# Four-layer graph network: a quarter of the last two node normalisations done in the graph layers, and the layers' bias as a one-row product on TensorE

## The diff under test

In the node stage the last two of a chunk's eight rows per partition leave out LND and LNE: VectorE and ScalarE handle six rows there, and the store to `tables[4]` carries six. This holds for 48 of the 49 chunks. The two rows are worked off in the graph layers instead, in twelve units of four chunks (4 x 2 = eight rows per partition): five units in the first layer, one every ninth chunk, five in the second, two in the third. A unit reads the rows of `x2` back (`tables[3]`), does both normalisations and the final one, and stores to `tables[4]` and to `out`. The read-back chunks `y` shrink to six rows.

In the graph layers, the bias `bs` times the root of the degree was added to the node's own rows by VectorE, four 128x128 instructions in each chunk, before TensorE turned them. Now TensorE writes it into PSUM itself, by a product of one row of `bs` with one row of roots (a new table `root_row`, made in the stage of scans), and four products with the identity add the own rows to it. These write their columns in edge order (every fourth column), so that the sum behind the scan reads `agg` straight, and the next layer's weight loads read `hT` with a stride.

In the diff, cut here, a unit's later steps (second normalisation, `bias3`, the final one, on VectorE at t - 6, 8, 10 and 12 and on ScalarE between them) follow the form of the steps shown.

```diff
+NODE_ROWS = 6
+LATE_UNIT = 4
+N_LATE = N_CH // LATE_UNIT * LATE_UNIT
...
+        def kept(c):
+            return NODE_ROWS if c < N_LATE else 2 * SUB
...
-                def apply(n, to, of, r, b, h, ready):
-                    for j in range(4):
-                        k = 4 * h + j
+                def apply(n, to, of, r, b, h, ready, rows=2 * SUB):
+                    for k in range(4 * h, min(4 * h + 4, rows)):
...
+                            apply(LNE, x3_b[q % 2], lambda k: s_b[q % 2][:, k * D:(k + 1) * D], r, b, h, "x3", kept(q))
...
-                        V.tensor_tensor(wide_rows(s_b[cw2 % 2][:]), wide_rows(x2_b[cw2 % 3][:]), row_of_all(beta2), ALU.add).then_inc(S("w2"), 1)
+                        V.tensor_tensor(some(s_b[cw2 % 2], cw2), some(x2_b[cw2 % 3], cw2), row_of_all(beta2, kept(cw2)), ALU.add).then_inc(S("w2"), 1)
...
-                        V.tensor_tensor(wide_rows(hd_b[q % 2][:]), wide_rows(x2_b[q % 3][:]), row_of_all(bo_c), ALU.add).then_inc(S("hd"), 1)
+                        V.tensor_tensor(some(hd_b[q % 2], q), some(x2_b[q % 3], q), row_of_all(bo_c, kept(q)), ALU.add).then_inc(S("hd"), 1)
...
-                        stats(LND, t, pairs(hd_b[q % 2]), 0, 4, "d_st")
+                        stats(LND, t, pairs(hd_b[q % 2]), 0, kept(q) // 2, "d_st")
...
-                        V.tensor_tensor(wide_rows(d_b[:]), wide_rows(hd_b[q % 2][:]), row_of_all(gamma2), ALU.mult).then_inc(S("dg"), 1)
+                        V.tensor_tensor(some(d_b, q), some(hd_b[q % 2], q), row_of_all(gamma2, kept(q)), ALU.mult).then_inc(S("dg"), 1)
...
-                        for k in range(8):
+                        for k in range(kept(q)):
                             V.scalar_tensor_tensor(out=blocks(s_b[q % 2])(k), in0=blocks(d_b)(k), scalar=rs[t % 2][:, LND, k:k + 1],
                                                    in1=blocks(s_b[q % 2])(k), op0=ALU.mult, op1=ALU.add).then_inc(S("s"), 1)
...
-                        stats(LNE, t, pairs(s_b[q % 2]), 0, 4, "e_st")
+                        v.wait_ge(S("s"), sum(kept(c) for c in range(q + 1)))
+                        stats(LNE, t, pairs(s_b[q % 2]), 0, kept(q) // 2, "e_st")
...
+                sp.wait_ge(S("root"), 1)
+                sp.dma_start(sections(root_row), root[:]).then_inc(S("root_out"), 16)
                 sp.wait_ge(S("own_fix"), 1)
...
+                act.wait_ge(S("cnt_fix"), 1)
+                nc.scalar.activation(root[:], cnt[0:SECT, :], ACT.Sqrt, bias=1.0).then_inc(S("root"), 1)
...
+            LATE_FIRST, LATE_LAST = ((0, 5), (5, 10), (10, 12))[layer]
+            LATE_AT, LATE_STEP = ((0, 9), (0, 9), (3, 20))[layer]
...
+            def late_unit(t):
+
+                k, rest = divmod(t - LATE_AT, LATE_STEP)
+                return k if t >= LATE_AT and rest == 0 and k < N_U else None
+
+            def late_rows(table, k):
+                c = (LATE_FIRST + k) * LATE_UNIT
+                rows = table[c * 2 * CH:(c + LATE_UNIT) * 2 * CH, :].rearrange("(c p j) f -> p c (j f)", p=P, j=2 * SUB)
+                return rows[:, :, NODE_ROWS * D:2 * SUB * D]
...
+                            sp.dma_start(root_e[t % 4][:], root_row[:, t * CH:(t + 1) * CH]).then_inc(S(f"root_in{t % 4}"), 16)
...
+                        k = late_unit(t)
+                        if k is not None:
+                            if k >= 2:
+                                sp.wait_ge(S("x3_u"), k - 1)
+                            sp.dma_start(late_tile(x2_u[k % 2]), late_rows(tables[3], k)).then_inc(S(f"x2_u_in{k % 2}"), 16)
+                        k = late_unit(t - 11)
+                        if k is not None:
+                            sp.wait_ge(S("x3_u"), k + 1)
+                            sp.dma_start(late_rows(tables[4], k), late_tile(x3_u)).then_inc(S("x3_u_out"), 16)
+                        k = late_unit(t - 15)
+                        if k is not None:
+                            sp.wait_ge(S("y_u"), k + 1)
+                            sp.dma_start(late_rows(out, k), late_tile(y_u)).then_inc(S("y_u_out"), 16)
...
                                 pe.wait_ge(S("agg"), t - 1)
                             pe.wait_ge(pool_dma[f"gcn{t % 6}"], gather_count(t))
                             turn(pe, T_X[t % 2], gs[t % 6]).then_inc(S("xsT_ps"), 1)
-                            pe.wait_ge(S("own_bias"), SUB * (t + 1))
+                            landed(pe, "root_in", 4, t)
                             if t >= 2:
                                 pe.wait_ge(S("with_self"), t - 1)
-                            turn(pe, T_O[t % 2], own[t % 4]).then_inc(S("own_ps"), 1)
+                            nc.tensor.matmul(T_O[t % 2], bs_row[layer][0:1, :], root_e[t % 4][:], start=True, stop=False, skip_group_check=True)
+                            landed(pe, "own_in", 4, t)
+                            for j in range(SUB):
+                                last = nc.tensor.matmul(edge_order(T_O[t % 2])[:, j, :], own[t % 4][:, j * D:(j + 1) * D], ident[:],
+                                                        start=False, stop=j == SUB - 1, skip_group_check=True)
+                            last.then_inc(S("own_ps"), 1)
                         k = ea_chunk(t - 2)
                         if k is not None:
                             pe.wait_ge(S(f"ea_in{k % 3}"), 32 * (k // 3 + 1))
...
+                            cols = edge_order(hT[c % 3])
                             if last_layer:
                                 if c >= 2:
                                     pe.wait_ge(S("v"), c - 1)
-                                turn(pe, T_W[c % 2], hT[c % 3]).then_inc(S("h_ps"), 1)
+                                for j in range(SUB):
+                                    last = nc.tensor.transpose(T_W[c % 2][:, j * D:(j + 1) * D], cols[:, j, :], ident[:])
+                                last.then_inc(S("h_ps"), 1)
...
                                     pe.wait_ge(S("xw"), c - 1)
-                                rows_times(pe, T_W[c % 2], hT[c % 3], WS[layer + 1]).then_inc(S("xw_ps"), 1)
+                                for j in range(SUB):
+                                    last = nc.tensor.matmul(T_W[c % 2][:, j * D:(j + 1) * D], cols[:, j, :], WS[layer + 1][:], start=True, stop=True)
+                                last.then_inc(S("xw_ps"), 1)
...
                         if live(t):
-                            landed(v, "own_in", 4, t)
-                            for j in range(SUB):
-                                k = t * SUB + j
-                                blk = own[t % 4][:, j * D:(j + 1) * D]
-                                V.scalar_tensor_tensor(out=blk, in0=bs_row[layer][:], scalar=root4[:, k:k + 1], in1=blk,
-                                                       op0=ALU.mult, op1=ALU.add).then_inc(S("own_bias"), 1)
...
-                            V.tensor_tensor(rows4(u[c % 2][:]), agg[c % 3].rearrange("f (p j) -> f j p", j=SUB), rows4(T_O[c % 2]), ALU.add).then_inc(S("with_self"), 1)
+                            V.tensor_tensor(u[c % 2][:], agg[c % 3][:], T_O[c % 2], ALU.add).then_inc(S("with_self"), 1)
...
+                        k = late_unit(t - 3)
+                        if k is not None:
+                            v.wait_ge(S(f"x2_u_in{k % 2}"), 16 * (k // 2 + 1))
+                            if k:
+                                v.wait_ge(S("s_u"), 8 * k)
+                            V.tensor_tensor(wide_rows(hd_u[:]), wide_rows(x2_u[k % 2][:]), row_of_all(bo_c), ALU.add).then_inc(S("hd_u"), 1)
+                            v.wait_ge(S("hd_u"), k + 1)
+                            if k:
+                                v.wait_ge(S("d_sd"), k)
...
+                                V.bn_stats(d_st[:, 6 * n:6 * n + 6], row_pair(hd_u, n)).then_inc(S("d_st"), 1)
+                        k = late_unit(t - 4)
+                        if k is not None:
+                            V.tensor_tensor(wide_rows(x2_u[k % 2][:]), wide_rows(x2_u[k % 2][:]), row_of_all(beta2), ALU.add).then_inc(S("w_u"), 1)
+                            v.wait_ge(S("d_st"), 4 * (k + 1))
...
+                        k = late_unit(t - 5)
+                        if k is not None:
+                            v.wait_ge(S("d_sd"), k + 1)
+                            V.reciprocal(d_rs[:], d_sd[:]).then_inc(S("d_rs"), 1)
+                            v.wait_ge(S("d_rs"), k + 1)
+                            v.wait_ge(S("w_u"), k + 1)
+                            v.wait_ge(S("dg_u"), k + 1)
+                            for j in range(2 * SUB):
+                                s_blk = blk_of(x2_u[k % 2], j)
+                                V.scalar_tensor_tensor(out=s_blk, in0=blk_of(hd_u, j), scalar=d_rs[:, j:j + 1], in1=s_blk,
+                                                       op0=ALU.mult, op1=ALU.add).then_inc(S("s_u"), 1)
```

(127 more changed lines are left out.)

16 lines of the change are left out of this document (10 added, 6 removed).

## What the kernel has to compute

```python
x = _layernorm(x + _L0_gnn_ref(...))   # GAT, 4 heads, self loops, then GELU, norm, residual
x = _layernorm(x + _L1_gnn_ref(...))   # GCN, 3 layers: relu(sum of norm * (h @ Ws[i])[src] + bs[i])
x = _layernorm(x + _L2_gnn_ref(...))   # attention: h = out @ Wo + bo + x; norm(h) * gamma + beta
x = _layernorm(x + _L3_gnn_ref(...))   # attention with edge features; out + bias
```

## Where the time went without the edit

| | before |
|---|---|
| time, median of 3 runs | 3896.17 us (3889.68 to 3896.53) |
| the profiled execution | 3895.7 us, span 3894.0 us |
| busy share of the span | PE 68%, DVE 87%, ACT 65%, POOL 63% |

### Profiler output for the unedited kernel

The page is one execution under the profiler, slowest core; times in us unless marked ns, Lnnn a source line. Parts: engine busy times, 40 slices in busy tenths (PEclk is TensorE's granted clock), DMA queues, the critical chain, the costliest instruction groups (busy, mean ns, idle before and its releaser), DMA issues. The chain is left out here.

```text
span 3894.0 us, 48029 instructions
## 1 busy us (share of the span) xinstructions
PE 2660.2 (68%) x11826; PEld 1721.7 (44%) x11826; DVE 3381.6 (87%) x7569; ACT 2533.1 (65%) x5535; POOL 2455.0 (63%) x2202
## 2 busy tenths in 40 slices
PE   5887777878761688856645545448887885666774
PEld 4655555555540344435545544424344442434442
DVE  6999999999987788858868869969999996998886
ACT  4788888888871476646646646637777775565554
POOL 4665566566650666527767767757766651777777
PEclk9999999999985777767667766768989887776555
DMA  4888877766652988838858868832333321433332
GB/s 106 195 203 194 196 198 201 200 194 201 200 174 86 253 255 252 254 102 252 268 190 256 261 196 252 246 122 81 90 85 87 82 78 53 107 98 93 96 95 63
DMA packets 402066, 644.05 MB, mean 165 GB/s; under 512 B 127455, under 2 KB 207720, under 8 KB 401790
## 3 DMA queue, kind: packets, MB, share of 16 engines
q1 hardware_dynamic: 332030, 527.96, 45.6%
q0 software_dynamic: 69760, 113.02, 12.3%
HBM read 347.78 MB, written 296.81 MB: 166 GB/s over the span
## 5 line engine op out<-in xcount | busy, mean ns | idle before, releaser
L1607 POOL DMA_INDIRECT gs_g<-table_xw,slot_idx x588 | 619.9, 1054 | 301.9 <-issue 262.1
L898 POOL DMA_INDIRECT gs_t<-table_x,slot_idx x392 | 438.1, 1118 | 307.7 <-POOLq L83 123.6
L507 POOL DMA_INDIRECT gs<-x,src_idx x200 | 218.3, 1092 | 336.4 <-DMA xd_rows<-gd 256.6
L1274 POOL DMA_INDIRECT slot_idx<-node_map,src_idx x200 | 240.6, 1203 | 189.8 <-DMA slot_idx<-node_map,src_idx 95.7
L378 PE MATMUL ps<-ident,own_g 128*128 128x128 f32 x588 | 141.0, 385 | 254.3 <-DVE own_g L1709 254.0
L1653 ACT ACTIVATE hT_g<-u_g 128x512 f32<-128x512 f32 x147 | 92.5, 629 | 336.4 <-DVE u_g L1721 336.4
L507 POOL DMA_INDIRECT gd<-x,dst_idx x200 | 247.3, 1236 | 60.9 <-issue 60.3
L1883 POOL DMA_INDIRECT out<-x_t,end_idx x196 | 234.2, 1195 | 62.4 <-issue 58.5
L898 POOL DMA_INDIRECT own_t<-table_x,own_idx x196 | 224.9, 1147 | 59.7 <-issue 59.4
L495 POOL DMA_INDIRECT node_map<-slot_no,end_idx x200 | 223.1, 1116 | 60.9 <-issue 60.3
L1714 DVE TENSOR_TENSOR_SCAN agg_g<-same_seg,agg_g,ps 128x512 f32<-128x512 uint8 x147 | 187.1, 1273 | 54.2 <-PE ps L378 54.1
(11 more groups left out here) (366 smaller groups left out, 9483.7 us busy)
## 6 DMA issues: line engine op xcount, KB each, us to landing
table_xw<-xw_b SPq DMA_DIRECT2D x147, 512.0 KB
table_x<-x_b SPq DMA_DIRECT2D x98, 512.0 KB, 2.7
own_g<-table_xw SPq DMA_DIRECT2D x147, 256.0 KB, 4.4
x_in<-x SPq DMA_DIRECT2D x49, 512.0 KB
y_g<-table_x SPq DMA_DIRECT2D x49, 512.0 KB, 6.5
table_xw<-xw_g SPq DMA_DIRECT2D x98, 256.0 KB
out<-y_g SPq DMA_DIRECT2D x49, 512.0 KB, 4.0
pen_t<-pen_row SPq DMA_DIRECT2D x98, 256.0 KB, 3.8
```

Of the source, the lines that this page charges most:

```text
L507: pool.indirect_dma_start(out=to[k % 3][:, j * D:(j + 1) * D], out_offset=None, in_=x, in_offset=bass.IndirectOffsetOnAxis(ap=of[:, n:n + ...
L898: pool.indirect_dma_start(out=self.B[L % RING][g][:, t * D:(t + 1) * D], out_offset=None, in_=table, in_offset=bass.IndirectOffsetOnAxis(a ...
L1274: pool.indirect_dma_start(out=slot_idx[:, t:t + 1], out_offset=None, in_=node_map, in_offset=bass.IndirectOffsetOnAxis(ap=src_idx[:, t:t + ...
L1607: pool.indirect_dma_start(out=gs[c % 6][:, j * D:(j + 1) * D], out_offset=None, in_=tables[layer], in_offset=bass.IndirectOffsetOnAxis(ap= ...
```

## Forecast, written ahead of the run

VectorE was taken to bound the node stage and GpSimd's gathers the graph layers. From 3896 us, 95 us gained in the node stage and 5 us lost in drains and scans gave near 3805 us, range 3770 to 3850 us.

## Timing with the edit

The edit saved 2.2% of the run time.

| | before | after |
|---|---|---|
| time, median | 3896.35 us (10 runs, 3889.68 to 3904.11) | 3808.36 us (9 runs, 3801.23 to 3835.50) |
| ratio | | 0.9784, 95% interval 0.9759 to 0.9808 |
| the profiled execution's span | 3894.0 us | 3802.9 us |
| busy share PE, DVE, ACT, POOL | 68, 87, 65, 63% | 77, 84, 67, 64% |

A forecast was written before the change was run, and what follows sets the result against it.

The forecast's parts named there:

- 2.25 us of VectorE in a round: Node stage: VectorE loses 0.55 us block updates, 0.8 statistics and 0.9 wide operations each round, 108 us in 48 rounds.
- 13 us off for other waits: Node stage: with ScalarE and TensorE near 17.5 us a round, returning waits cut the gain from 108 to 95 us.
- statistics (0.8 us): Node stage, each round: VectorE is spared two statistics of 0.36 to 0.42 us, counted as 0.8 us.
- wide operations (0.9 us): Node stage, each round: VectorE is spared a quarter of three wide operations of 1.21 us, counted as 0.9 us.
- the 17.5 us forecast: Node stage: ScalarE and TensorE stay near 17.5 us while rounds shrink from about 22 to 20 us.
- unchanged but for 5 us: Graph layers and scans: 5 us lost in drains before barriers and in the longer chain of the scans' stage.
- VectorE's exchange of work: Graph layers: twelve units bring VectorE 156 us, the bias there releases 168 us, and shrunken `y` chunks release more.
- no engine passes GpSimd's 5.4 us a chunk: Graph layers: GpSimd's four gathers, 1.36 us each, take 5.4 us a chunk, and every other engine stays within that.
- The strongest way to a slower time: Graph layers: unit bursts delay the scan, 0.8 us in each of 147 chunks, 118 us, giving 3918 us; slower 0.05.
- twice that as the upper bound: Graph layers: the one-row product costs TensorE 0.59 us at full clock, at most twice that at the lower one.

## Afterwards

### Why the prediction was right, and what in it was not

**The main cause.** The change saves 88 us because VectorE sets the pace of the node stage (busy 294 of 300 us before and after) and is spared two of eight rows of two normalisations there: the stage went from 1061.8 to 973.1 us. With VectorE put back to eight rows, and everything else of the change kept, the kernel took 3896.23 us, ratio 1.0013 (0.9997 to 1.0029) to the kernel before, and the stage 1060.6 us.

**The size of the saving.** The prediction counted 2.25 us of VectorE in a round, 108 us in 48 rounds, and took 13 us off for other waits: 95 us. The instructions that left measure 2.0 us: 0.52 in block updates (28.4/104 x 8 less 25.0/90 x 6), 0.66 in statistics, 0.80 in the three wide operations, which fell from 1.21 to 0.94 us each. The round went from 22.12 to 20.27 us (1061.8 and 973.1 us over 48), 1.85 us. So the sum was near because two errors cancelled in part: statistics (0.8 us) and wide operations (0.9 us) were counted too dear, 108 us in all where 95 left, and of the 13 us of waits that were to return only some 6 did. The stage gave 88.7 us and not 95. ScalarE and TensorE are at 17.4 and 17.8 us of the 20.27 us round (257.3 and 262.7 of 300 us), near the 17.5 us forecast.

**The graph layers.** The prediction had them unchanged but for 5 us, because GpSimd's gathers set the pace and VectorE's exchange of work (the units come, the bias goes) would fit behind them. The layers are unchanged (862.1 and 861.3 us), but not for that reason, and in this part the forecast was lucky: a gain and a loss of like size cancel. With the units' arithmetic left out and only their transfers kept, the layers took 835.9 us and the kernel 3776.14 us, ratio 0.9717 (0.9690 to 0.9743): relieving VectorE of the bias and of a quarter of the rows read back gives 26 us, and the units take 25 us back. Of the 26 us, 22.2 are time by which gathers last over their 1.00 us (33.9 us in the kernel before, 11.7 with copies). The step that failed is that nothing is paid as long as "no engine passes GpSimd's 5.4 us a chunk": VectorE's work is paid for well below saturation, since an operation with two inputs from SBUF holds gathers that start during it. The 5.4 us a chunk that was taken for the gathers' own pace held such waits already; undisturbed, four gathers take 4 x 1.30 = 5.2 us. TensorE, too, passed that pace at times: with the bias moved and no units it was busy for 25.00 of 25.00 us at a granted clock of 0.50 (1.2 GHz) and took 6.70 us a chunk.

**The strongest way to a slower time.** It was put as bursts of the units on VectorE and ScalarE that hold up the scan which frees the gathers' buffers, up to 118 us. The danger was real, though it came mostly by other paths, and the bias on TensorE is what averted most of it. With the units kept and the bias left on VectorE the kernel took 3873.63 us, ratio 0.9945 (0.9926 to 0.9965), with layers of 931.6 us; with the bias moved and no units it took 3879.68 us, ratio 0.9962 (0.9950 to 0.9975), with layers of 853.2 us. By itself the move of the bias is worth 9 us in the layers, beside the units 70. Of these 70 us, 28.4 are gathers that last longer, 17.0 gaps at the two barriers between the layers and 21.3 the time behind the last gather, in which VectorE works off what it has left; gathers waited only some 2.5 us more for anything else, free buffers included.

**What holds the gathers.** In a kernel whose units only copy their rows, the units' four wide VectorE operations (4.9 us a unit) put back on scratch tiles raised the ratio from 0.9717 to 0.9765 (0.9743 to 0.9786); the twelve statistics, eight block updates and small ones (about 8 us a unit) left it at 0.9719 (0.9696 to 0.9742). In the layers the first cost 14.2 us, 12.4 of it in longer gathers, the second 3.6 us and 0.7. It is thus not VectorE's time as such but the operations with two inputs from SBUF, the long ones above all: nearly all the time by which gathers last over 1.00 us lies in gathers that end 0.85 to 0.90 us after one. Short ones hold gathers too where they are many: the bias on VectorE, four 128x128 operations a chunk, held 11.5 us in the kernel before. The Trainium skill names the conflict in "SBUF — State Buffer", section "Who interferes with whom": a VectorE instruction with two SBUF inputs contends with a GpSimd instruction that reads SBUF. The trace agrees: gathers, whose indices lie in SBUF, end 0.87 us after such an addition, whereas beside sums with one input in PSUM they last 1.00 us. That it is the reading of the indices which has to wait is not shown. The same section says that a probe did not show such an addition (`tensor_tensor`) stalling DMA, and infers why; here it does hold transfers by index, the longest for 3.13 us instead of 1.00, so for these the measurement decides.

**What stays open.** 7.6 us of the units' 25.4 us come from neither half alone; the gaps at the two barriers (41.0 us with whole units, 34.3 with copies) point to the units' last steps behind the last gathers: before each barrier ScalarE runs the last unit's eight final applications (3.2 us) ahead of the layer's last eight copies of results (`xw`). No run moved them.

### What to carry to other kernels

Moving work from a stage where an engine is full to one where it has room is priced by the first stage's round, here 1.85 us for 2.0 us of instructions; the second stage's price is what the engine that sets its pace has to wait for, and not the moved work's busy time. Two engines can be coupled without a semaphore between them: look for instructions of the pacing engine that last longer than their median, and for what the other engines run when they start. And a part of a change that brings little alone (9 us) may be what makes the other part affordable (70 us): measure it both ways before it is dropped.

### What the runs showed of the hardware

- GpSimd's gathers by index wait for VectorE's operations with two inputs from SBUF. In the run with the units and the bias on VectorE one gather waited for two in a row (to 2302.52 us, where the second one ends, and 0.88 us more):

```profile
2300.17 1.22 DVE L1861 TENSOR_TENSOR x_u_g<-x_u_g,beta 128x1024 f32<-128x1024 f32 x1
...
2300.59 2.81 POOL L1691 DMA_INDIRECT gs_g<-table_xw,slot_idx  x1 [0.30 <-issue]
...
2301.30 1.22 DVE L1863 TENSOR_TENSOR hd_u_g<-hd_u_g,gamma 128x1024 f32<-128x1024 f32 x1
```

- The added products left TensorE little room in the layers. In 200 us of the second layer its busy time went from 111.6 to 175.9 us, and its granted clock, a mean of its two levels of 1.2 and 2.4 GHz, from 0.70 to 0.85; a turn of the gathered rows went from 353 to 303 ns. The one-row product took 0.71 us on the mean, where 0.59 us had been taken for full clock and twice that as the upper bound.
- Writing the products in edge order cost TensorE little: in the changed kernel's first two layers the median is 276 ns, against 273 ns for the turns of the gathered rows, which write straight. It let VectorE's sum read straight: 0.66 us instead of 1.05 us. The weight loads that now read with a stride went from 279 to 329 ns although the granted clock was higher, and the products that use them from 362 to 405 ns; whether the stride is the cause was not run alone.
